# The halves of the rotary embedding are swapped by transfers within the chip instead of by a matrix product

**Profiler page.** The page is one execution under the profiler, slowest core; times in us unless marked ns, Lnnn a source line. Parts: engine busy times, 40 slices in busy tenths (PEclk is TensorE's granted clock), DMA queues, the critical chain, the costliest instruction groups (busy, mean ns, idle before and its releaser), DMA issues. The chain is left out here.

```text
span 5108.5 us, 86609 instructions
## 1 busy us (share of the span) xinstructions
PE 3917.5 (77%) x34498; PEld 3056.3 (60%) x34498; DVE 3256.4 (64%) x3200; ACT 1477.7 (29%) x2724; POOL 1298.9 (25%) x750
## 2 busy tenths in 40 slices
PE   0379888998887987765667776677978788886888
PEld 0257666776676876654444444444756666765776
DVE  8764456454554665465999999996655455554444
ACT  1432222222221003312444444442123333331000
POOL 2322333122320000000555555551002222230000
PEclk9788778987787999977999999998999899998999
DMA  0320000000020000000000000001010000002000
GB/s 24 141 75 26 18 10 26 27 27 18 10 118 18 0 0 0 9 0 37 34 35 34 34 34 34 34 0 72 0 50 1 2 2 2 2 2 79 18 18 26
DMA packets 18216, 140.14 MB, mean 27 GB/s; under 512 B 3772, under 2 KB 4424, under 8 KB 6504
## 3 DMA queue, kind: packets, MB, share of 16 engines
q1 hardware_dynamic: 17896, 135.48, 6.8%
HBM read 109.65 MB, written 24.76 MB: 26 GB/s over the span
## 5 line engine op out<-in xcount | busy, mean ns | idle before, releaser
L325 PE MATMUL banks<-arena 128*128 128x260 bf16 x4096 | 1143.4, 279 | 134.0 <-DVE arena L379 81.7
L326 PE MATMUL banks<-arena 128*128 128x260 bf16 x4096 | 1135.9, 277 | 11.4 <-issue 11.4
L327 PE MATMUL banks<-arena 128*128 128x260 bf16 x4096 | 1135.3, 277 | 0.0
L1579 POOL TENSOR_TENSOR arena<-arena 128x1040 f32<-128x1040 f32 x256 | 629.3, 2458 | 1293.5 <-POOLq L1507 867.1
L1677 PE MATMUL banks<-arena 128*128 128x260 f32 x2048 | 562.9, 423 | 229.5 <-DVE arena L1612 228.7
L1677 PEld LDWEIGHTS banks<-arena 128*128 128x128 f32 x2048 | 402.0, 205 | 388.7 <-DVE arena L1612 324.7
L1600 DVE TENSOR_TENSOR_SCAN arena<-banks,arena 128x1040 f32<-128x1040 f32 x256 | 591.7, 2311 | 8.4 <-issue 5.1
L325 PEld LDWEIGHTS banks<-arena 128*128 128x128 bf16 x4096 | 401.4, 98 | 238.6 <-issue 120.5
L1640 ACT ACTIVATE banks<-arena 128x256 f32<-128x256 f32 x1024 | 426.1, 463 | 377.2 <-DVE arena L1600 377.2
L326 PEld LDWEIGHTS banks<-arena 128*128 128x128 bf16 x4096 | 406.1, 99 | 101.6 <-issue 13.6
L327 PEld LDWEIGHTS banks<-arena 128*128 128x128 bf16 x4096 | 399.9, 98 | 69.8
(11 more groups left out here) (259 smaller groups left out, 6270.0 us busy)
## 6 DMA issues: line engine op xcount, KB each, us to landing
arena<-bc_scratch SPq DMA_DIRECT2D x8, 4160.0 KB, 13.7
arena<-h_scratch SPq DMA_DIRECT2D x16, 1040.0 KB, 5.0
arena<-in_qkv_w SPq DMA_DIRECT2D x12, 1024.0 KB, 4.9
h_scratch<-arena SPq DMA_DIRECT2D x1, 8320.0 KB, 22.4
out_h<-arena SPq DMA_DIRECT2D x8, 1040.0 KB, 3.9
arena<-in_base_w SPq DMA_DIRECT2D x8, 1024.0 KB, 8.1
h_scratch<-arena SPq DMA_DIRECT2D x7, 1040.0 KB, 4.6
arena<-h_scratch SPq DMA_DIRECT2D x1, 7280.0 KB, 21.1
```

What stands on the lines that cost most here:

```text
L325: pe.matmul(out, w_of(k, 0), x_of(k, 0), start=first and k == 0, stop=False)
L326: pe.matmul(out, w_of(k, 0), x_of(k, 1), start=False, stop=False)
L327: mm = pe.matmul(out, w_of(k, 1), x_of(k, 0), start=False, stop=last and k == kts - 1)
L1579: g.tensor_tensor(st[i % ST], ux[:, m, :].unsqueeze(1).broadcast_to([P, UN, CT]), words(BC_AT + slot * BC_W + q * UW, UN, CT), ALU.mult).t ...
```

**Starting point.**

| what | value |
|---|---|
| median of 3 runs | 5108.79 us (5104.52 to 5112.59) |
| the profiled execution: own time, span | 5110.28 us, 5108.5 us |
| busy over the span | PE 3917.5, DVE 3256.4, ACT 1477.7, POOL 1298.9 us |
| mean granted clock of TensorE | 0.876 |
| first and last of the joining matmuls (L1978) start at | 3802.4 and 4541.1 us |
| joining passes L1978 | x160: two passes each for 80 tiles |

**Task.**

```python
def _rope(t, cos, sin):
    t = t.reshape(*t.shape[:-1], 2, D // 2)
    t1, t2 = (t[..., 0, :], t[..., 1, :])
    return jnp.concatenate([t1 * cos - t2 * sin, t1 * sin + t2 * cos], axis=-1)
xq = (x @ wq + bq).reshape(B, S, H, D)
xk = (x @ wk + bk).reshape(B, S, KV, D)
xv = (x @ wv + bv).reshape(B, S, KV, D)
q = _rope(xq, cos, sin)
k = _rope(xk, cos, sin)
...
scores = jnp.einsum('bqhd,bkhd->bhqk', q, k) / jnp.sqrt(jnp.float32(D))
probs = jax.nn.softmax(scores.astype(jnp.float32), axis=-1)
out = jnp.einsum('bhqk,bkhd->bqhd', probs, v).reshape(B, S, E)
```

**Modification.** Eight transfers of 16 partitions each copy `raw` into the sine buffer with neighbouring groups of 16 partitions exchanged, once ScalarE has written it; GpSimd multiplies the copy in place with sines that already carry the sign, and adds the cosine part. TensorE has no part in the rotation any more, ScalarE and VectorE read the sum from on-chip memory instead of PSUM, and the step that rounds tile m stands one tile later in the order. The table counts the rotation's cost as 0.

```diff
+        raw_x = tsin
+        sin_signed = [words(o + i * S, S) for i in range(2)]
...
-            if 1 <= m <= NR7:
-                fill.append(("rope", m - 1, 0))
+            if 2 <= m <= NR7 + 1:
+                fill.append(("rope", m - 2, 0))
...
-        cost = dict(gemm=0.68, rope=0.9, mean=0.45, var=0.45, turn=0.85)
+        cost = dict(gemm=0.68, rope=0.0, mean=0.45, var=0.45, turn=0.85)
...
             elif what == "rope":
-                r_free(pe, what, m, d)
-                pe.wait_ge(QG.sem, QG.at(f"sin{m}", d))
-                pe.matmul(r_ps, ident, tcos[m % 2], start=True, stop=False)
-                pe.matmul(r_ps, const("rotate"), tsin[m % 2], start=False, stop=True).then_inc(QP.done(f"rope{m}"), 1)
+                pass
...
-                a.wait_ge(QP.sem, QP.at(f"rope{m}", d))
+                a.wait_ge(QG.sem, QG.at(f"rope{m}", d))
                 dst = qs7[p][:, m] if m < KT else ks7[p][:, m - KT]
-                a.activation(dst[:, 0], r_ps, ACT.Copy).then_inc(QA.done(f"hi{m}"), 1)
+                a.activation(dst[:, 0], tcos[m % 2], ACT.Copy).then_inc(QA.done(f"hi{m}"), 1)
...
                 if m >= 2:
-                    g.wait_ge(QP.sem, QP.at(f"rope{m - 2}", d))
+                    g.wait_ge(QV.sem, QV.at(f"lo{m - 2}", d))
...
-                for x, dst in (("cos", tcos), ("sin", tsin)):
+                for x, src, dst in (("cos", raw, tcos), ("sin", raw_x, tsin)):
+                    if x == "sin":
+                        g.wait_ge(swapped[m % 2], d * (NR7 // 2 * SWAPS * 16) + (m // 2 + 1) * SWAPS * 16)
                     g.tensor_tensor(dst[m % 2].rearrange("p (b s) -> p b s", b=CB),
...
+                g.wait_ge(QG.sem, QG.at(f"sin{m}", d))
+                g.tensor_tensor(tcos[m % 2], tcos[m % 2], tsin[m % 2], ALU.add).then_inc(QG.done(f"rope{m}"), 1)
...
+                        sp.wait_ge(QA.sem, QA.at(f"ev{m}", d))
+                        if m >= 2:
+                            sp.wait_ge(QG.sem, QG.at(f"rope{m - 2}", d))
...
+                        for i in range(SWAPS):
+                            sp.dma_start(raw_x[m % 2][16 * i:16 * i + 16], raw[m % 2][16 * (i ^ 1):16 * (i ^ 1) + 16]
+                                         ).then_inc(swapped[m % 2], 16)
```

More of the change, by code:

```diff
@@ L132, in constant_table @@
     put("eps", np.full((P, 1), EPS))
+    put("half_sign", np.where(p % HD < HD // 2, -1.0, 1.0)[:, None])
     put("count", np.tile(np.arange(P), (P, 1)))
@@ L1863, in build @@
         raw = [words(raw_at + i * CT, CT) for i in range(2)]
+        o += 96
+        raw_x = tsin
+        sin_signed = [words(o + i * S, S) for i in range(2)]
+        assert o + 2 * S <= XS1_AT, (o + 2 * S, XS1_AT)
+        o -= 96
         v7_all = [words(STAGE_AT + SLOTS * STAGE_W + i * CB * 256, CB, 256) for i in range(2)]
         pt7_all = [words(o - 2 * QT * S + i * QT * S, QT * S) for i in range(2)]
-        V.layer([f"clear{i}" for i in range(4)], 1)
+        V.layer([f"clear{i}" for i in range(4)] + ["sign0", "sign1"], 1)
         with nc.Block() as block:
@@ L1870, in _ @@
                 clear_rest(v, *v7_all, *pt7_all)
+                for i, x in enumerate("qk"):
+                    v.tensor_scalar(sin_signed[i], const(f"sin_{x}"), const("half_sign"), None, ALU.mult
+                                    ).then_inc(V.done(f"sign{i}"), 1)
         V.close()
@@ L1909, in build @@
         for what, m, _ in fill:
-            if what != "gemm":
+            if what not in ("gemm", "rope"):
                 r_before[what, m] = last
@@ L1915, in build @@
         QV, QG = Steps(sem("projection_vector_steps")), Steps(sem("projection_gpsimd_steps"))
-        QP.layer([f"{x}{m}" for x, m, i in fill if x in ("rope", "turn") or (x == "gemm" and i == 3)])
+        QP.layer([f"{x}{m}" for x, m, i in fill if x == "turn" or (x == "gemm" and i == 3)])
         QA.layer([y for x, m, i in fill for y in
@@ L1920, in build @@
         QV.layer([f"lo{m}" for m in range(NR7)])
-        QG.layer([f"{x}{m}" for m in range(NR7) for x in ("cos", "sin")])
+        QG.layer([f"{x}{m}" for m in range(NR7) for x in ("cos", "sin", "rope")])
+        SWAPS = 2 * 4
+        swapped = [sem(f"rope_halves_swapped_{i}") for i in range(2)]
         ln_open(LN_BY_VECTOR)
@@ L1947, in r_free @@
             who, k = r_before[what, m]
-            if who == "rope":
-                pe.wait_ge(QV.sem, QV.at(f"lo{k}", d))
-            elif who == "mean":
+            if who == "mean":
                 pe.wait_ge(LV.sem, LV.at("center", d))
@@ L1953, in r_free @@
                 pe.wait_ge(LV.sem, LV.at("n1", d))
-            elif (what, m) == ("rope", 0):
+            elif (what, m) == ("mean", 0):
                 round_before(pe, QA, f"vt{k}", d)
@@ L2028, in project_g @@
                 if m >= 2:
-                    g.wait_ge(QP.sem, QP.at(f"rope{m - 2}", d))
+                    g.wait_ge(QV.sem, QV.at(f"lo{m - 2}", d))
                 else:
-                    round_before(g, QP, f"rope{NR7 - 2 + m}", d)
-                for x, dst in (("cos", tcos), ("sin", tsin)):
+                    round_before(g, QV, f"lo{NR7 - 2 + m}", d)
+                for x, src, dst in (("cos", raw, tcos), ("sin", raw_x, tsin)):
+                    if x == "sin":
+                        g.wait_ge(swapped[m % 2], d * (NR7 // 2 * SWAPS * 16) + (m // 2 + 1) * SWAPS * 16)
                     g.tensor_tensor(dst[m % 2].rearrange("p (b s) -> p b s", b=CB),
-                                    raw[m % 2].rearrange("p (b s) -> p b s", b=CB),
-                                    const(f"{x}_q" if m < KT else f"{x}_k").unsqueeze(1).broadcast_to([P, CB, S]), ALU.mult
+                                    src[m % 2].rearrange("p (b s) -> p b s", b=CB),
+                                    (const(f"{x}_q" if m < KT else f"{x}_k") if x == "cos" else
+                                     sin_signed[0 if m < KT else 1]).unsqueeze(1).broadcast_to([P, CB, S]), ALU.mult
                                     ).then_inc(QG.done(f"{x}{m}"), 1)
+                g.wait_ge(QG.sem, QG.at(f"sin{m}", d))
+                g.tensor_tensor(tcos[m % 2], tcos[m % 2], tsin[m % 2], ALU.add).then_inc(QG.done(f"rope{m}"), 1)
         def project_v(v, d, p, nxt, what, m, i):
@@ L2042, in project_v @@
                 dst = qs7[p][:, m] if m < KT else ks7[p][:, m - KT]
-                v.tensor_tensor(dst[:, 1], r_ps, dst[:, 0], ALU.subtract).then_inc(QV.done(f"lo{m}"), 1)
+                v.tensor_tensor(dst[:, 1], tcos[m % 2], dst[:, 0], ALU.subtract).then_inc(QV.done(f"lo{m}"), 1)
             elif what == "mean":
@@ L2062, in _, with swap @@
                     stage_sp(sp, u, unit)
+                def swap(d):
+                    QA.here = QG.here = 0
+                    for m in range(NR7):
+                        sp.wait_ge(QA.sem, QA.at(f"ev{m}", d))
+                        if m >= 2:
+                            sp.wait_ge(QG.sem, QG.at(f"rope{m - 2}", d))
+                        else:
+                            round_before(sp, QG, f"rope{NR7 - 2 + m}", d)
+                        for i in range(SWAPS):
+                            sp.dma_start(raw_x[m % 2][16 * i:16 * i + 16], raw[m % 2][16 * (i ^ 1):16 * (i ^ 1) + 16]
+                                         ).then_inc(swapped[m % 2], 16)
+                for c in range(NC):
+                    swap(c)
             @block.vector
```

**Outcome.** Change in run time: +0.43%.

The changed kernel takes 5133.86 us (median of 6 runs, 5118.41 to 5137.04) against 5109.11 us before (6 runs, 5103.78 to 5112.59): a ratio of 1.0043, 95% interval 1.0028 to 1.0059. It is slower by about 25 us.

What follows compares the result with a forecast made beforehand. TensorE, 86% busy beside the attention, was taken as the bound: 75 us saved, less 17 and 18, plus 3 from the opening, gave 43 to 50 off 5108.8; forecast 5060 us, 8 in 10 between 5028 and 5095.

Steps and rivals of the forecast that it cites:

- the third of the costs: GpSimd, per tile: a 0.67 us addition and an in-order wait for eight transfers, 2 to 4 us, absorbed by idle time and lead.
- the way to a slower kernel: Eight transfers landing serially, 12 us a tile; GpSimd needs 13.3 us per 9.2 us tile, about 5400 us; slower 0.08.
- The opening fill: Ahead of the attention: 10 product pairs of 1.07 us go, each showing a 0.8 us bank wait; 3 us saved.
- TensorE's saved work: TensorE loses two f32 rotation products per tile, 1.07 us for each of 80; 75 us for the 70 beside the attention.
- The first cost: Between projection tiles TensorE shows its wait for ScalarE to empty the one bank: about 3 a chunk, 7 x 3 x 0.8 = 17 us.
- The second cost: Products no longer hide part of the softmax chain and the transposes' evictions: 2 to 3 us a chunk, about 18 us.

**Why the prediction was wrong.**

The forecast was 5060 us, 8 in 10 between 5028 and 5095, faster with 0.83; measured were 5133.86 us, slower by 25. Below, the loop is the stretch from the first to the last matmul of the attention scores, 741.1 us before and 774.3 us in the changed kernel; 70 of the 80 rotations are made beside it, the other 10 in the opening fill ahead of it.

**The main cause.** The normalisation of the softmax stood behind the wait for the swapped half in GpSimd's order, and TensorE's transposes waited for the normalisation, 33.1 us in the loop, a wait that the kernel before does not have. With only the sine product and the addition moved one tile later in GpSimd's order, and the transfers left as they were, the kernel took 5056.4 us instead of 5133.9; in the loop TensorE's idle time fell by 33 us, which is what the wait for the normalisation had cost, and its busy time for the same instructions by 25 us, at a granted clock of 0.89 instead of 0.86.

**The step that failed** was the third of the costs that the forecast set against the saving, the swap by transfers: "eight parts of 16 KB I estimate at 2 to 4 us, which GpSimd's idle time and the two-group lead of the normalisation absorb". One transfer lands in 1.8 us, but eight follow one another 0.63 us apart, and in the tile looked at the swapped half was usable 6.73 us after the projection had been written. And idle time of an engine absorbs a wait only if the work behind the wait is not urgent: before the change GpSimd had 528 us idle in the loop's 741 us, but its order is fixed, and in the changed kernel the wait for the transfers, 4.0 us a tile (280.5 us for 70), stood ahead of normalisations whose input was ready. The lead was one group and not two: the kernel's order has the normalisation of group i - 1 in step i and its transposes in step i + 1. Before, the normalisation ended 5.0 us ahead of its transposes (median of 64); in the changed kernel it started 4.9 us after its input was ready, and 0.8 us of the lead were left. The forecast named as the way to a slower kernel that the transfers land one after another, 1.5 us each, until GpSimd is full; they did follow one another, at 0.63 us, and did harm long before GpSimd was full.

The Trainium skill, "DMA: Bandwidth & Descriptors", section "Rules for kernel authors", says that two transfers to disjoint halves of the partitions serialize, because they share the same 16 DMA engines, and that one transfer over 128 partitions should be used instead. The trace agrees that the transfers follow one another: in the opening fill 80 of them took 52.35 us without a pause, and a tile came every 5.07 us with eight each, against 3.56 us before. It does not show the reason given, since the DMA engines were busy for only 0.10 of that stretch; here the spacing is that of the one queue on which they were issued. The exchange was tried neither with fewer transfers nor from two queues.

**The opening fill.** Forecast 3 us shorter; measured, from the first projection to the first score, 63.1 us against 51.4, because the transfers set the pace: with GpSimd's order mended and the transfers kept it still took 62.6 us. With the transfers left out it took 47.5 us, 3.9 shorter than before, so the reckoning without them held.

**TensorE's saved work.** The forecast counted 1.07 us for each pair of products, 75 us beside the attention. Put back on TensorE as products that nobody reads, they lengthened the changed kernel by 10 us of 86 by the medians, and its loop by 25 us in the traces: once the transposes wait for GpSimd, most of that work fits into waits. Even with the order mended the loop came down by 25 us (741.1 to 716.1), where the forecast had 40. The forecast's sum was also loose: 75 less 17 and 18, plus 3, is 43, and no choice within its own terms (2 to 3 us a chunk for the softmax chain) gives more than 47, where it says 43 to 50.

**The waits given back.** The first cost in the forecast, 17 us, was for TensorE's wait between two projection tiles, until ScalarE has emptied the one bank. In the loop that wait grew by 34 us, twice as much, from 11.3 to 45.5 us, in 44 places where the forecast had counted 21. Part of it is the transfers: with them left out it was 33.2 us. With the unread products back it was 24.5 us, still twice that of the kernel before, so the products' absence is not all of it either; the new table, which counts the rotation as 0 and so sets the pieces elsewhere, may be the rest, but was not run alone. The second cost, 18 us for the softmax chain and the evictions, did not come in that form: the transposes' wait for ScalarE fell from 51.1 to 28.5 us and the wait for the residual addition rose from 19.9 to 32.4 us.

**What the sum had left out is the clock.** In the loop the granted clock went from 0.91 to 0.86 as TensorE's idle time rose from 119 to 163 us, so 280 fewer matmuls took only 11 us off the busy time. With GpSimd's order mended and the same instructions, it came back to 0.89 with 130 us idle; with the unread products put back it was only 0.87 with 134 us idle, so the idle time alone does not settle it. The Trainium skill, "TensorE: Matmul & The Clock Gate", Part 1, says that the full clock is held by activity and not by default; the fall from 0.91 to 0.86 and the return to 0.89 agree with that, while the run with the unread products, with TensorE busy for 0.83 of the loop against 0.82 and yet at the lower clock, does not bear it out.

**What hid part of the loss.** The new column of constants moved every buffer behind it by one word. Alone in the kernel before, it gave 5094.6 us, 12 us less, a ratio of 0.9978 (0.9967 to 0.9988), so by estimate the rotation's own part of the change costs about 37 us (25 + 12). The code behind the loop took 493 to 500 us in the changed kernel and the three kernels made from it and 513 to 522 us in the kernel before; about 11 us of that are waits of TensorE without a visible cause that only the kernel before has, with the column and without, and why is open. The 5056.4 us of the mended order is therefore no proof of the forecast's sum, although it lies near it: part of it comes from code that the sum did not speak of.

**What to carry to other kernels.**

Before work is moved to an engine with much idle time, look at what stands behind it in that engine's order: a wait for a transfer belongs behind the work whose input is ready, here one tile later, which was worth 77 us without changing a single operation. Count small transfers by their number and not by their bytes (16 KB landed in 1.8 us here, 32.5 KB in 1.5), and read the cost of eight from the time between two issues, not from the landing of one. And when work is taken off TensorE, reckon with its clock: waits that take its place can make the remaining matmuls slower.

**What was not expected of the hardware.**

Small transfers from one queue held it for 0.589 us each at the median (0.548 at least) and started 0.63 us apart, though 16 KB each and with the DMA engines busy for 0.10 of the time, with 1.8 us from issue to landing.

VectorE's subtraction that leaves the rounding's rest took longer once its operands came from on-chip memory (outside PSUM) and GpSimd worked at the same time. By the grouped lines in the loop of the changed kernel (busy us, mean ns, idle before) it took 701 ns:

```profile
L2054 DVE TENSOR_TENSOR arena<-arena 128x260 bf16<-128x260 f32 x70 | 49.1, 701 | 282.4 <-ACT arena L2021 282.4
```

and with GpSimd's order mended 439 ns:

```profile
L2061 DVE TENSOR_TENSOR arena<-arena 128x260 bf16<-128x260 f32 x70 | 30.7, 439 | 255.5 <-ACT arena L2021 255.5
```

Before, with one operand in PSUM, it took 427 ns. In the changed kernel one of 1.42 us began at 4317.16 beside a normalisation that GpSimd ended at 4318.30, and itself ended at 4318.58. The Trainium skill, "GPSIMD Engine Reference", section "1. Specifications", says that GpSimd shares its access to on-chip memory with VectorE, with contention for VectorE instructions with two operands there; this pair agrees. So does the whole trace of the changed kernel: of the 80 subtractions, the 38 that no GpSimd instruction overlapped took 430 ns at most, and the 24 that took over 600 ns all overlapped one. In the kernel before 44 of 80 overlapped one and took 426 ns on average. No run was made for it alone. It is not the main cause: TensorE's wait for VectorE's residual addition was 32.4 us in the changed kernel and 31.3 with the order mended.

Moving the buffers behind the new column by 4 bytes made the kernel about 12 us faster, most of it ahead of the stage, in code that was otherwise the same; which instructions gain by it was not looked into.
